# The last pair's second half of the block, done sequence by sequence

**Trace summary.** The page is one execution under the profiler, slowest core; times in us unless marked ns, Lnnn a source line. Parts: engine busy times, 40 slices in busy tenths (PEclk is TensorE's granted clock), DMA queues, the critical chain, the costliest instruction groups (busy, mean ns, idle before and its releaser), DMA issues.

```text
span 773.8 us, 26942 instructions
## 1 busy us (share of the span) xinstructions
PE 725.0 (94%) x10944; PEld 583.4 (75%) x10944; DVE 540.4 (70%) x1282; ACT 548.1 (71%) x975; POOL 573.1 (74%) x858
## 2 busy tenths in 40 slices
...
DMA packets 55612, 16.69 MB, mean 22 GB/s; under 512 B 37696, under 2 KB 54976, under 8 KB 55488
## 3 DMA queue, kind: packets, MB, share of 16 engines
...
## 4 chain that ended last, share of the span: by engine, by line
PE 79%; ACT 9%; DVE 9%; issue 2%; POOL 1%; DMA 0%; DVEq 0%; ACTq 0%; POOLq 0%
PE D L767 12%; PE D L683 9%; PE bx L795 8%; PE bx L823 8%; PE D L864 8%; PE bo L835 7%; PE D L685 6%; PE D L684 6%; PE D L751 4%; PE bx L719 3%; DVE nm L979 3%; ACT L675 2%; PE bx L818 2%; ACT act L675 2%; PE D L849 2%
## 5 line engine op out<-in xcount | busy, mean ns | idle before, releaser
L979 DVE TENSOR_REDUCE nm<-bx 128x8 f32<-128x512 f32 (+4 forms) x160 | 146.2, 964 | 60.3 <-PE bx L725 50.4
L565 POOL TENSOR_TENSOR psum<-psum,pT 128x368 f32<-128x368 f32 (+1 forms) x192 | 162.5, 846 | 7.5
L658 ACT ACTIVATE pT<-bx 128x1872 f32<-128x1872 f32 x64 | 111.8, 1747 | 18.9 <-PE bx L725 11.6
L767 PE MATMUL D<-wdown,act 128*128 128x128 f32 x768 | 92.8, 278 | 3.0 <-DVE act L938 2.9
L767 PEld LDWEIGHTS D<-wdown,act 128*128 128x128 f32 x768 | 89.0, 192 | 8.0 <-DVE th L931 2.9
L931 DVE SCALAR_TENSOR_TENSOR th<-th,D 128x512 f32<-128x512 f32 x96 | 64.8, 684 | 40.1 <-ACT th L641 39.8
L567 POOL TENSOR_TENSOR psum<-pT 128x128 f32<-128x128 f32 (+2 forms) x160 | 88.6, 571 | 0.0
L641 ACT ACTIVATE th<-D 128x512 f32<-128x512 f32 x96 | 55.8, 592 | 36.1 <-PE D L685 31.2
L938 DVE TENSOR_TENSOR act<-th,D 128x512 f32<-128x512 f32 x96 | 64.6, 683 | 23.7 <-PE D L685 23.2
L795 PE MATMUL bx<-kT,qblk 32*128 32x156 f32 (+3 forms) x2048 | 77.0, 287 | 1.4 <-DVE nm L979 1.4
L795 PEld LDWEIGHTS bx<-kT,qblk 32*128 32x128 f32 x2048 | 68.3, 186 | 9.1 <-issue 5.9
...
## 6 DMA issues: line engine op xcount, KB each, us to landing
...
vblk<-vn SPq DMA_DIRECT2D x256, 16.0 KB, 1.9
...
```

Of the source, the lines that this page charges most:

```text
L565: pool.tensor_tensor(to, to, p[0], ALU.add).then_inc(acc_done.sem, 1)
L658: sc.activation(pT[w][:, :, at:at + wide], bxv[:, :, 0:wide], ACT.Exp, scale=HD ** -0.5).then_inc(exp_done.sem, 1)
L767: mm = pe.matmul(to[:, t * D:(t + 1) * D], act[SIDE[w]][:, n, t * P:(t + 1) * P], wdown[:, n], start=(n == 0), stop=(n == CH - 1))
L979: ins = ve.tensor_reduce(nm[w][:, run[0]:run[-1] + 1].rearrange("p b g -> p g b"), bxv[:, :, at:at + wide * len(run)].rearrange("p g (b c) ...
```

**Old kernel.**

| | before |
|---|---|
| median of 3 runs (lowest to highest) | 776.76 us (776.49 to 776.90) |
| profiled execution: its time, its span | 775.59 us, 773.8 us |
| TensorE (PE) busy | 725.0 us, 94% |
| VectorE (DVE), ScalarE (ACT), GpSimd (POOL) busy | 540.4, 548.1, 573.1 us |
| PE busy in 400 to 680 us | 272.97 of 280 us |
| PE busy in 730 to 774 us, warm matmuls included | 30.99 of 44 us |

**Computes.**

```python
x = x + 0.5 * ffn(layernorm(x), w_gate, w_up, w_down)          # "ffn1": silu(gate) * up, then down
h = layernorm(x)
x = x + attn_block(h)   # attention (16 heads, window 125), "wo" times ls1 added to h = u;
                        # layernorm(u), "w1", exact gelu, "w2" times ls2 added to u
x = x + 0.5 * ffn(layernorm(x), w_gate, w_up, w_down)          # "ffn2", same weights
```

**Change tried.** The last pair's wo, gelu part, ffn2 and store are split in two: each part is done for sequence 0 (tiles 0 and 1) and for sequence 1 (tiles 2 and 3), on half of the columns. The bank that a part writes is the same as before, and each half waits for the half that had the bank before it. The two runs of zero matmuls (20 and 4) among the last pair's parts go; the run of 8 stays. The FIRST and LAST tables of all engines are also reordered in many places, and two runs of zero matmuls in the first pairs change length, from 2 to 3 and from 9 to 7; the repeated ORDER tables stay. The core of the diff (the tables of VectorE here, those of the other engines alike; all split parts slice their tiles as the last hunks do):

```diff
-    (0, "warm", 9), (0, "max", 1, 0), (1, "lnT", "attn"), (0, "warm", 5), (0, "max", 1, 1), (0, "nmT", 0),
+    (0, "warm", 7), (0, "max", 1, 0), (1, "lnT", "attn"), (0, "warm", 5), (0, "max", 1, 1), (0, "nmT", 0),
...
-    (2, "w1", 3), (2, "w2"), (1, "pv", 1), (1, "warm", 8), (1, "wo"), (2, "lnT", "ffn2"),
-    (2, "gate", "ffn2", 0), (2, "gate", "ffn2", 1),
-    (2, "up", "ffn2", 0), (2, "gate", "ffn2", 2), (2, "up", "ffn2", 1), (2, "up", "ffn2", 2), (1, "lnT", "gelu"),
-    (2, "down", "ffn2"), (1, "w1", 0), (1, "w1", 1), (1, "w1", 2), (1, "w1", 3), (1, "w2"), (1, "warm", 20), (1, "lnT", "ffn2"),
-    (1, "warm", 4), (1, "gate", "ffn2", 0), (1, "gate", "ffn2", 1), (1, "up", "ffn2", 0),
-    (1, "gate", "ffn2", 2), (1, "up", "ffn2", 1),
-    (1, "up", "ffn2", 2), (1, "down", "ffn2"),
...
+    (2, "w1", 2), (2, "w1", 3), (2, "w2"), (1, "pv", 1), (1, "wo", "sequence 0"), (1, "warm", 8), (1, "wo", "sequence 1"),
+    (2, "lnT", "ffn2"), (2, "gate", "ffn2", 0), (2, "gate", "ffn2", 1), (2, "up", "ffn2", 0), (2, "gate", "ffn2", 2),
+    (2, "up", "ffn2", 1), (2, "up", "ffn2", 2), (1, "lnT", "gelu", "sequence 0"), (1, "lnT", "gelu", "sequence 1"),
+    (2, "down", "ffn2"), (1, "w1", 0, "sequence 0"), (1, "w1", 1, "sequence 0"), (1, "w1", 2, "sequence 0"),
+    (1, "w1", 3, "sequence 0"), (1, "w1", 0, "sequence 1"), (1, "w1", 1, "sequence 1"), (1, "w2", "sequence 0"),
+    (1, "w1", 2, "sequence 1"), (1, "w1", 3, "sequence 1"), (1, "w2", "sequence 1"), (1, "lnT", "ffn2", "sequence 0"),
+    (1, "gate", "ffn2", 0, "sequence 0"), (1, "gate", "ffn2", 1, "sequence 0"), (1, "lnT", "ffn2", "sequence 1"),
+    (1, "up", "ffn2", 0, "sequence 0"), (1, "up", "ffn2", 1, "sequence 0"), (1, "gate", "ffn2", 2, "sequence 0"),
+    (1, "up", "ffn2", 2, "sequence 0"), (1, "gate", "ffn2", 0, "sequence 1"), (1, "gate", "ffn2", 1, "sequence 1"),
+    (1, "up", "ffn2", 0, "sequence 1"), (1, "gate", "ffn2", 2, "sequence 1"), (1, "up", "ffn2", 1, "sequence 1"),
+    (1, "up", "ffn2", 2, "sequence 1"), (1, "down", "ffn2", "sequence 0"), (1, "down", "ffn2", "sequence 1"),
 )
...
-    (2, "sg", "ffn2", 2), (2, "mul", "ffn2", 2), (2, "res", "ffn2"), (1, "x2"), (1, "stat", "ffn2"), (1, "lo", "ffn2"),
-    (1, "sg", "ffn2", 0), (1, "mul", "ffn2", 0), (1, "sg", "ffn2", 1), (1, "mul", "ffn2", 1), (1, "sg", "ffn2", 2),
-    (1, "mul", "ffn2", 2), (1, "res", "ffn2"),
...
+    (1, "u2", "sequence 0"), (1, "stat", "gelu", "sequence 0"), (1, "u2", "sequence 1"), (2, "lo", "ffn2"),
+    (1, "stat", "gelu", "sequence 1"), (2, "sg", "ffn2", 0), (2, "mul", "ffn2", 0), (2, "sg", "ffn2", 1),
+    (2, "mul", "ffn2", 1), (2, "sg", "ffn2", 2), (2, "mul", "ffn2", 2), (2, "res", "ffn2"), (1, "x2", "sequence 0"),
+    (1, "stat", "ffn2", "sequence 0"), (1, "x2", "sequence 1"), (1, "stat", "ffn2", "sequence 1"),
+    (1, "lo", "ffn2", "sequence 0"), (1, "sg", "ffn2", 0, "sequence 0"), (1, "sg", "ffn2", 1, "sequence 0"),
+    (1, "lo", "ffn2", "sequence 1"), (1, "mul", "ffn2", 0, "sequence 0"), (1, "mul", "ffn2", 1, "sequence 0"),
+    (1, "sg", "ffn2", 2, "sequence 0"), (1, "mul", "ffn2", 2, "sequence 0"), (1, "sg", "ffn2", 0, "sequence 1"),
+    (1, "mul", "ffn2", 0, "sequence 1"), (1, "sg", "ffn2", 1, "sequence 1"), (1, "sg", "ffn2", 2, "sequence 1"),
+    (1, "mul", "ffn2", 1, "sequence 1"), (1, "mul", "ffn2", 2, "sequence 1"), (1, "res", "ffn2", "sequence 0"),
+    (1, "res", "ffn2", "sequence 1"),
 )
...
+HALVES = ("sequence 0", "sequence 1")
+def without_half(which):
+
+    if which and which[-1] in HALVES:
+        return tuple(which[:-1]), HALVES.index(which[-1])
+    return tuple(which), None
...
-        before[pair, part] = user.get(BANK[part])
-        user[BANK[part]] = part, pair
+        bank = BANK[without_half(part)[0]]
+        before[pair, part] = user.get(bank)
+        user[bank] = part, pair
...
-    def of(self, pair, n=None):
-        return max(pair * self.per + (self.per if n is None else n), 0)
+    def of(self, pair, n=None, half=None):
+        return max((pair + (half or 0)) * self.per + (self.per if n is None else n), 0)
...
-                part(pair, pair % 2, name, *which)
+                which, half = without_half(which)
+                part(pair, pair % 2, name, *which, **({} if half is None else {"h": half}))
+
+        def tiles(h):
+
+            return slice(0, NT) if h is None else slice(NT // 2 * h, NT // 2 * (h + 1))
+
+        def span(h):
+            return slice(0, TOK) if h is None else slice(T * h, T * (h + 1))
+
+        def each(h):
+            return range(NT)[tiles(h)]
...
-                    sp.wait_ge(out_done.sem, out_done.of(i))
-                    sp.wait_ge(out_stored.sem, out_stored.of(i - 1))
-                    sp.dma_start(out_view[i], x2[par][:]).then_inc(out_stored.sem, 16)
+                    sp.wait_ge(out_done.sem, out_done.of(i, None, h))
+                    sp.wait_ge(out_stored.sem, out_stored.of(i - 1, None, h))
+                    sp.dma_start(out_view[i][:, tiles(h)], x2[par][:, tiles(h)]).then_inc(out_stored.sem, 16)
...
-                    pool.wait_ge(lnv_done[w].sem, lnv_done[w].of(i))
+                    pool.wait_ge(lnv_done[w].sem, lnv_done[w].of(i, None, h))
-                    pool.tensor_tensor(by[:], lnv[w][par][:, 0], mhalf[:], ALU.pow).then_inc(rs.sem, 1)
+                    pool.tensor_tensor(by[:, tiles(h)], lnv[w][par][:, 0, tiles(h)], mhalf[:, tiles(h)], ALU.pow).then_inc(rs.sem, 1)
...
-                    three_products(bd[BANK[name, w, c]][:], [z[:, c * P:(c + 1) * P] for z in weight], [z[:] for z in hT[w]])\
+                    three_products(bd[BANK[name, w, c]][:, span(h)], [z[:, c * P:(c + 1) * P] for z in weight], [z[:, span(h)] for z in hT[w]])\
...
```

More of the change, by code:

```diff
@@ L79 @@
     (0, "up", "ffn1", 0), (0, "gate", "ffn1", 2),
-    (0, "up", "ffn1", 1), (0, "up", "ffn1", 2), (0, "warm", 2), (0, "down", "ffn1"), (0, "warm", 20),
+    (0, "up", "ffn1", 1), (0, "up", "ffn1", 2), (0, "warm", 3), (0, "down", "ffn1"), (0, "warm", 20),
     (0, "lnT", "attn"), (0, "warm", 10), (0, "qk", 0), (1, "lnT", "ffn1"),
     (0, "qk", 1), (1, "gate", "ffn1", 0), (1, "gate", "ffn1", 1), (1, "up", "ffn1", 0), (1, "gate", "ffn1", 2),
-    (1, "up", "ffn1", 1), (1, "up", "ffn1", 2), (0, "max", 0, 0), (1, "down", "ffn1"), (0, "v"), (0, "max", 0, 1),
-    (0, "warm", 9), (0, "max", 1, 0), (1, "lnT", "attn"), (0, "warm", 5), (0, "max", 1, 1), (0, "nmT", 0),
+    (1, "up", "ffn1", 1), (1, "up", "ffn1", 2), (0, "max", 0, 0), (1, "down", "ffn1"), (0, "max", 0, 1), (0, "v"),
+    (0, "warm", 7), (0, "max", 1, 0), (1, "lnT", "attn"), (0, "warm", 5), (0, "max", 1, 1), (0, "nmT", 0),
     (1, "qk", 0), (0, "main", 0, 0), (1, "qk", 1),
@@ L87 @@
     (2, "gate", "ffn1", 2), (2, "up", "ffn1", 0), (0, "main", 1, 0), (2, "up", "ffn1", 1), (2, "up", "ffn1", 2),
-    (0, "main", 1, 1), (2, "down", "ffn1"), (1, "max", 0, 0), (0, "pv", 0), (1, "v"), (1, "max", 0, 1), (2, "lnT", "attn"),
+    (0, "main", 1, 1), (2, "down", "ffn1"), (1, "v"), (1, "max", 0, 0), (0, "pv", 0), (1, "max", 0, 1), (2, "lnT", "attn"),
     (1, "max", 1, 0), (0, "pv", 1), (1, "max", 1, 1), (3, "lnT", "ffn1"), (2, "qk", 0), (1, "nmT", 0), (1, "main", 0, 0),
-    (2, "qk", 1), (1, "nmT", 1), (3, "gate", "ffn1", 0), (0, "wo"), (1, "main", 0, 1), (3, "up", "ffn1", 0),
+    (1, "nmT", 1), (2, "qk", 1), (3, "gate", "ffn1", 0), (0, "wo"), (1, "main", 0, 1), (3, "up", "ffn1", 0),
     (3, "gate", "ffn1", 1), (3, "gate", "ffn1", 2), (1, "main", 1, 0), (3, "up", "ffn1", 1), (3, "up", "ffn1", 2),
     (2, "max", 0, 0), (3, "down", "ffn1"), (2, "max", 0, 1), (0, "lnT", "gelu"), (2, "v"), (1, "main", 1, 1), (1, "pv", 0),
[3 rows of a table removed]
[3 rows of a table added]
     (2, "main", 1, 0), (4, "up", "ffn1", 0), (4, "gate", "ffn1", 2), (0, "gate", "ffn2", 0), (4, "up", "ffn1", 1),
@@ L110 @@
     (3, "max", 0, 0), (6, "up", "ffn2", 2), (2, "down", "ffn1"), (3, "v"), (5, "lnT", "gelu"), (3, "max", 0, 1),
-    (4, "pv", 0), (3, "max", 1, 0), (6, "down", "ffn2"), (5, "w1", 0), (5, "w1", 1), (5, "w1", 2), (5, "w1", 3),
+    (4, "pv", 0), (6, "down", "ffn2"), (3, "max", 1, 0), (5, "w1", 0), (5, "w1", 1), (5, "w1", 2), (5, "w1", 3),
     (2, "lnT", "attn"), (3, "max", 1, 1), (5, "w2"), (3, "nmT", 0), (2, "qk", 0), (1, "lnT", "ffn1"), (3, "nmT", 1),
     (4, "pv", 1), (3, "main", 0, 0), (1, "gate", "ffn1", 0), (2, "qk", 1), (4, "wo"), (3, "main", 0, 1),
[3 rows of a table removed]
[3 rows of a table added]
     (4, "lnT", "gelu"), (3, "pv", 0), (2, "max", 0, 1), (1, "down", "ffn1"), (5, "down", "ffn2"), (4, "w1", 0),
[L118 to L122, removed]
[11 rows of a table removed]
[4 rows of a table added]
+    (1, "max", 0, 1), (1, "v"), (3, "lnT", "gelu"), (1, "max", 1, 0), (4, "down", "ffn2"), (3, "w1", 0), (3, "w1", 1),
+    (1, "max", 1, 1), (1, "nmT", 0), (3, "w1", 2), (3, "w1", 3), (1, "main", 0, 0), (3, "w2"), (1, "nmT", 1),
+    (1, "main", 0, 1), (2, "pv", 1), (1, "main", 1, 0), (3, "lnT", "ffn2"), (2, "wo"), (3, "up", "ffn2", 0),
```

(139 more changed lines are left out.)

93 lines of the change are left out of this document (40 added, 53 removed), and 79 rows, old and new, of tables (PE_FIRST, PE_LAST, POOL_FIRST, POOL_LAST).

**Outcome.** Change in run time: +0.63%.

The changed kernel takes 781.78 us (median of 8 runs, 778.80 to 783.47) against 776.62 us before (8 runs, 775.67 to 777.36). The ratio is 1.0063, with a 95% interval of 1.0043 to 1.0083: slower by 0.43 to 0.83%. The prediction was 775.0 us, with 779.0 us as its upper bound.

The account below looks back on a forecast made before the run. TensorE was taken to bound the unchanged middle, so the outcome lay in the first and last pairs: 1.2 us gained by the first pairs' order and 0.6 us by the split, for 775.0 us, range 771.0 to 779.0 us.

Parts of the forecast that it names:

- the strongest way to a slower end: Last pair after w2: zero matmuls gone, clock about half, remaining ffn2 matmuls up to twice as long; 778.5 us; slower: 0.28.
- its sum: First pairs and last pair: 1.2 us from the new order and 0.6 us left from the split; predicted time 775.0 us.
- the gains of 0.6 and 1.2 us: 0.6 us left from splitting the last pair after its stores; 1.2 us on average from the first pairs' new order.
- 1.2 us up to the last residual: Last pair: with parts at half durations, the down product and then the last residual end 1.2 us earlier.
- 0.6 us in the end: End of the last pair: what is left of the 1.2 us after the second store waits for the first.
- both halves of w2: Last pair: sequence 0 leaves w2 near 750 us, 2.6 us earlier than undivided; sequence 1 near 753.7 us, 1.2 us later.
- give back 0.6 us: End of the last pair: the second store waits for the first, which loses about 0.6 us of the gain.
- a gain of 1.2 us: First pairs: new order and changed zero runs may avoid the clock's fall to 0.57 for 4 us; 1.2 us on average.

**Why the prediction was wrong.**

**The main cause.** The kernel became slower mainly because the change took out the 24 zero matmuls that stood in the last pair and put nothing in their place, so that TensorE had too little to do, in small pieces, and its clock fell to half for stretches of the last 45 us. With only the last pair's part of the change (the halves, and the zero matmuls gone) the kernel took 779.75 us against 775.69 us; with 29 zero matmuls put into its idle gaps, and nothing else changed, it took 775.66 us. The undivided kernel without the 24 zero matmuls took 778.94 us against 775.69 us. The change itself came down from 5.2 us over the kernel before to 1.5 us over it by the filling. In the trace of the change 256-column products at 766 us follow each other after 0.21 us, where with the filling the same products follow after 0.12 us. No kernel was run with the halves and the 20 and 4 zero matmuls in their old places, and 4.1 and 3.25 us are not apart beyond the noise: what the halves add to the low clock is not shown.

**The clock was named, but left out of the sum.** This is the step that failed. The prediction gave the fall of the clock as the strongest way to a slower end, near 778.5 us, and gave slower a chance of 0.28; in its sum the removed zero matmuls stood at nothing. It saw the gap after w2, the removed zero runs and an example of such a fall at 84 us in the trace of before. These belonged into the likeliest case: leaving only the zero runs out of the kernel before cost 3.25 us, so they were needed where they stood. With them left out TensorE idled for 5.67 us behind w2, and the next matmuls ran at a granted clock of 0.50, where the kernel before has 1.00. The Trainium skill, page "TensorE: Matmul & The Clock Gate", section "What's actually happening", puts it so: "the default state is throttled, and activity releases the throttle." The traces agree: 0.50 behind that gap, 1.00 where zero matmuls fill it.

**The size of that rival.** The prediction put it at about 3.5 us over its own likeliest end. That size was near: the filling gave back 4.1 us in the kernel with only the last pair's part, and 3.6 us in the change. The rival's end of 778.5 us was still 3.3 us short: it kept the gains of 0.6 and 1.2 us, which did not come, and it had no term for the 1.5 us that stay when the clock is kept up. One fall was foreseen, behind the gap after w2. The trace of the change has three groups of them: 738 to 742 us in the fifteenth pair's ffn2, 762 to 770 us, and 772 to 776 us. The last two stand in the chain of half-width parts, behind gaps of 0.75 to 1.99 us.

**The gain of the split at full clock.** The prediction counted 1.2 us up to the last residual and 0.6 us in the end. With the clock kept up, the kernel with only the last pair's part shows none: 775.66 against 775.69 us. The table lays the kernel before beside the changed kernel with the filling, in executions whose second attention products start within 0.02 us of each other, in us:

| step | before | predicted | change, clock kept up |
|---|---|---|---|
| w2 ends (sequence 0; sequence 1) | 752.5 | 750; 753.7 | 751.1; 755.0 |
| last down ends | 770.4 | 769.2 | 771.3 |
| second residual ends | 771.1 | 769.9 | 771.8 |
| span ends | 773.8 | 773.2 | 774.0 |

(Ends are start plus duration in the timeline; the predicted residual is 1.2 us ahead of the one before, and the predicted end 0.6 us ahead.) The direction was right for both halves of w2, first half earlier, second later. The sizes were too good by 1.1 and 1.3 us. The trace shows one reason: the transposes of sequence 1 in the gelu part wait 1.19 us until sequence 0's have been copied out of the shared bank, and the down projection of pair 15, queued behind them, starts at 742.59 us instead of 742.17 us. Another was overlooked: both halves of the last down projection write one bank, so the second waits 0.51 us for the first one's residual, at the very end, where nothing hides it. The two smaller stores went better than feared: 2.2 us from the last residual to the end of the span, against 2.7 us, so they did not give back 0.6 us. A store of 128 KB landed in 1.8 us, one of 256 KB in 2.3 us.

**The new order of the first pairs.** It was counted as a gain of 1.2 us, as it might avoid the fall of the clock at 84 us. It did not: the changed kernel has the same fall, in its profiled execution even for longer (0.50 in 84 to 88 us, 0.74 in 88 to 92 us). Ahead of it the longest gap of TensorE grew from 1.56 to 2.46 us. The first tables alone took 776.79 us, 1.1 us over before, with an interval that just reaches zero. All reordering without the split, its zero runs kept, took 778.35 us against 775.46 us, 2.9 us over before, with an interval of 2.2 to 4.5 us. So no gain came from the new order, and for all the reordering together the sign was wrong beyond the noise; for the first tables alone a loss is not shown. Why the reordering as a whole costs more than its first tables stays open. The granted clock points to a part of it: in the changed kernel with the filling, four runs at 0.998 or more took 774.30 to 775.84 us, as long as before, and the six at 0.991 to 0.996 took 776.92 to 779.95 us. That is a relation between runs, not a test. A fall of the clock at 665 to 675 us, seen in the trace of the change (0.66 in 670 to 675 us), is not proof against the new order: two kernels with the old order there show it too in their traces (0.82 and 0.68 in 665 to 670 us), and the profiled execution with all the reordering alone does not.

**What does not add up.** The last pair's part costs 4.1 us and the reordering 2.9 us by themselves, 7.0 us in sum, and together 5.2 us. The intervals are 2.5 to 5.0, 2.2 to 4.5 and 3.3 to 6.4 us, and both parts go with a lower clock, so they need not add. Which of the two is the larger these intervals do not say. That the clock in the last 45 us carries most of the loss of the change rests on the filling, which took 5.2 us down to 1.5 us (0.4 to 2.8 us).
